# VectorE's loop written out, and two waits in another order, in a selective-scan layer

## The edit

VectorE's program calls its chunk body for every chunk with a plain number, so that it has no loop and no values from a register. In the even steps, which wait both for the clip of the step before and for a new pair of `xb`, the wait for the clip is now written first.

```diff
@@ -882,10 +882,10 @@
                         dve.wait_ge(decay_ready, k + 1)
                     if first and t == 0:
                         dve.wait_ge(silu_done, 5)
+                    if not (first and t == 0):
+                        dve.wait_ge(clipped, k * T + t)
                     if t % 2 == 0:
                         dve.wait_ge(x_bc, k * PAIRS + (t // 2 + 1))
-                    if not (first and t == 0):
-                        dve.wait_ge(clipped, k * T + t)
                     dve.scalar_tensor_tensor(out=w[:, :], in0=g[:, (t - 1) % RING, :], scalar=par[kp][:, 0, t:t + 1],
                                              in1=xb[t % XB][:, :], op0=ALU.mult, op1=ALU.add).then_inc(x_used, 1)
                     if has(k, 0, NCH - 3):
@@ -895,7 +895,8 @@
                     if has(k, 0, NCH - 3):
                         between(k, kp, (t, 1))
 
-            chunks(dve, one)
+            for k in range(-3, NCH):
+                one(k, k % 2)
```

## The program it belongs to

```python
xr, gate = jnp.split(x @ W_in.T, 2, axis=-1)
xr = xr + t_emb[:, None, :]
xc = conv4(xr) + b_conv                      # causal, 4 taps, per channel
xc = jax.nn.silu(xc)
xn = layernorm(xc) * ln_g + ln_b
Bm, Cm, dt = jnp.split(xn @ W_xproj.T, 3, axis=-1)
dt = jnp.tanh(dt @ W_dt.T + b_dt) * 0.01
Ad = 1.0 + dt * -jnp.tanh(A_log)
Bd = Bm * jnp.minimum(jnp.linalg.norm(xn, axis=-1, keepdims=True), 1.0)

def step(h, inputs):                         # 1024 steps, one after the other
    ad, bd, xt, ct = inputs
    h = jnp.clip(h * ad[:, :, None] + bd[:, :, None] * xt[:, None, :], -10.0, 10.0)
    return (h, jnp.einsum('bd,bdh->bh', ct, h))

y = scan(step) + D * xn
out = x + y * jax.nn.silu(gate) @ W_out.T
```

## Baseline

| | |
|---|---|
| time, median of 3 (lowest to highest) | 1611.79 us (1611.03 to 1614.73) |
| profiled execution: its own time, its span | 1612.18 us, 1610.4 us |
| granted TensorE clock, mean | 0.951 |
| TensorE busy | 1478.4 us, 92% |
| VectorE busy | 1345.3 us, 84% |
| ScalarE busy | 979.4 us, 61% |
| GpSimd busy | 910.1 us, 57% |
| multiply-add, 1024 times | 765.5 us busy, 748 ns each, 135.9 us idle ahead of it |
| clip, 1024 times | 524.1 us busy, 512 ns each, 25.8 us idle ahead of it |

### Profiler output for the unedited kernel

How to read it: one execution, slowest core, us unless ns; L and a number is a source line. 1 busy time by engine, 2 the same in 40 slices (tenths; PEclk the granted TensorE clock), 3 DMA queues, 4 the chain that set the end, 5 groups by cost and what they waited for, 6 DMA issues and landing times.

```text
span 1610.4 us, 32264 instructions
## 1 busy us (share of the span) xinstructions
PE 1478.4 (92%) x9824; PEld 900.2 (56%) x9824; DVE 1345.3 (84%) x2492; ACT 979.4 (61%) x2471; POOL 910.1 (57%) x793
## 2 busy tenths in 40 slices
PE   5478999989999999999999999998999899998884
PEld 4465656656555565655556565555666555654331
DVE  2228999979899898988989798988989799999993
ACT  3566766656667566656776566766667576674100
POOL 2345577646666665656667565664766566666111
PEclk8779999989999999999999999998999999999986
DMA  5212333332323333332333333233333323333300
GB/s 186 53 37 60 74 73 69 76 80 58 70 64 74 74 61 80 75 69 49 74 78 66 72 75 69 64 69 69 63 73 78 78 51 69 70 74 75 67 14 20
DMA packets 159975, 110.78 MB, mean 69 GB/s; under 512 B 74864, under 2 KB 142704, under 8 KB 159744
## 3 DMA queue, kind: packets, MB, share of 16 engines
q1 hardware_dynamic: 159872, 109.73, 30.3%
HBM read 32.10 MB, written 8.39 MB: 25 GB/s over the span
## 4 chain that ended last, share of the span: by engine, by line
DVE 54%; PE 26%; issue 13%; ACT 4%; DVEq 1%; POOL 1%; DMA 0%; SPq 0%; POOLq 0%; ACTq 0%
DVE w L889 28%; DVE g L894 23%; PE b_bank L338 8%; PE y_ps L378 4%; PE xb L363 3%; ACT taps L617 3%; PE o_ps L415 3%; PE o_ps L401 2%; PE a_bank L338 2%; PE a_bank L354 1%; PE o_ps L394 1%; DVE u L813 1%; DVEq L888 0%; DMA w_in_s<-w_in_d 0%; PE b_bank L426 0%
## 5 line engine op out<-in xcount | busy, mean ns | idle before, releaser
L889 DVE SCALAR_TENSOR_TENSOR w<-g,par,xb 128x512 f32<-128x512 f32 x1024 | 765.5, 748 | 135.9 <-PE xb L363 41.0
L894 DVE TENSOR_SCALAR g<-w 128x512 f32<-128x512 f32 x1024 | 524.1, 512 | 25.8
L338 PEld LDWEIGHTS b_bank<-x_t,w_in_s 128*128 128x128 f32 x2048 | 258.5, 198 | 91.5 <-issue 79.1
L617 ACT ACTIVATE taps<-b_bank,vec_s 128x128 f32<-128x128 f32 x1024 | 271.3, 414 | 51.4 <-PE b_bank L338 51.4
L338 PE MATMUL b_bank<-x_t,w_in_s 128*128 128x128 f32 x2048 | 284.8, 288 | 15.5 <-ACT taps L617 10.9
L378 PE MATMUL y_ps<-g,cw 128*32 128x512 f32 x2048 | 280.4, 620 | 6.3 <-DVE g L894 6.2
L401 PE MATMUL o_ps<-w_out_s,yg 128*128 128x512 f32 x512 | 278.4, 640 | 3.4 <-POOL yg L926 3.4
L363 PE MATMUL xb<-xs,uw 64*128 64x512 bf16 x1024 | 227.7, 441 | 56.0 <-DVE w L889 55.0
L221 POOL TENSOR_TENSOR cv<-taps 128x512 f32<-128x512 f32 x61 | 73.7, 1208 | 309.2 <-ACT xc L607 290.5
L363 PEld LDWEIGHTS xb<-xs,uw 64*128 64x128 bf16 x1024 | 73.2, 139 | 252.3 <-DVE w L889 160.3
L918 POOL TENSOR_TENSOR y_sum<-y_sum,d_xn 128x512 f32<-128x512 f32 x64 | 89.3, 1396 | 178.5 <-ACT y_sum L584 178.5
(11 more groups left out here) (105 smaller groups left out, 1670.5 us busy)
## 6 DMA issues: line engine op xcount, KB each, us to landing
xs<-parts SPq DMA_DIRECT2D x512, 128.0 KB
x_in<-x_d SPq DMA_DIRECT2D x32, 256.0 KB
x_gin<-x_d SPq DMA_DIRECT2D x32, 256.0 KB
uw<-u_turned SPq DMA_DIRECT2D x512, 4.0 KB
x_res<-x_d SPq DMA_DIRECT2D x32, 256.0 KB
out_d<-o_sb SPq DMA_DIRECT2D x32, 256.0 KB
w_in_s<-w_in_d SPq DMA_DIRECT2D x4, 512.0 KB, 7.5
w_in_s<-w_in_d SPq DMA_DIRECT2D x1, 2048.0 KB, 11.3
```

The costliest lines, as they stand in the source:

```text
L338: mm = pe.matmul(bank[:, TOK * s:TOK * s + TOK], w_in_s[:, c, col0 + chan(jh):col0 + chan(jh) + P], src[:, c, :], start=(c == 0), stop=(c ...
L617: last = act.activation(taps[quad][:, d, tap, :, HIST:HIST + T], b_bank[:, TOK * d:TOK * d + TOK].rearrange("p (b t) -> p b t", b=B), ACT. ...
L889: dve.scalar_tensor_tensor(out=w[:, :], in0=g[:, (t - 1) % RING, :], scalar=par[kp][:, 0, t:t + 1], in1=xb[t % XB][:, :], op0=ALU.mult, op ...
L894: dve.tensor_scalar(g[:, t % RING, :], w[:, :], LIM, -LIM, ALU.min, ALU.max).then_inc(clipped, 1)
```

## On the chip

Change in run time: -3.6%.

The kernel takes 1552.51 us after the change (1549.65 to 1553.02), against 1612.12 us before: a ratio of 0.9637, 95% interval 0.9615 to 0.966, or 59.6 us less.

The account below looks back on a forecast made before the run. The prediction took VectorE's serial chain of two operations per step as the bound. From 1611.8 us it took 46 us for the loop's halts and 20 us for the waits, giving 1546 us, 8 times in 10 between 1524 and 1568 us.

Parts of the forecast that it names:

- second term: Waits in VectorE's even steps: gap from clip to multiply-add falls 0.11 to 0.03 us, 36 us in all, 20 counted.
- First term: VectorE's loop: idle at eleven turn-backs, alternately about 5.3 and 3.4 us, together about 48 us, goes; 46 us counted.
- The estimate of 44.4 us per chunk without the halt: VectorE's loop: two chunks take about 93 us; less 4.3 us of stall, that is 44.4 us each.
- five written-out chunks: VectorE's chunks before the first turn-back, taken as written out: 44.5 us each, so stalled time is not caught up elsewhere.
- The side on which it could have ended otherwise: VectorE's straight program: thirteen halts of 4.5 us, TensorE swallowing the waits' gain, about 1623 us; slower by over 0.2%: 0.03.

## Looking back

### Why the prediction was right in the total and wrong in its second term

**The main cause is that VectorE no longer halts for its instructions in the loop.** VectorE does the scan's two operations in turn, a multiply-add and a clip, in a loop of 12 turns of two chunks (a chunk is 32 steps). Before the change it stood still at each of the eleven turn-backs from one turn to the next, for 5.2 and 3.0 us in turn, 46.6 us by the gaps in its timeline, while packets of instructions came in. That these halts are worth nearly the whole gain was shown by a kernel with the loop and the waits of before, in which only 64 idle instructions were put at the start of VectorE's program: 1555.1 us, against 1612.5 us before and 1552.5 us after the change. Its DMA view has no instruction packet between 350 and 1250 us, where the kernel before has 47. The Trainium skill, "Runtime: NRT & Kernel Launch", section "Instruction fetch mechanics", says that a taken branch whose target is outside the two pages of instructions held has to wait for a transfer; the runs agree, and add that the place of the loop decides.

**First term, the halts: 46 us predicted, right in kind and too small.** The prediction took eleven halts of about 4.3 us and counted them nearly one for one. With the loop written out and the old order of the waits kept the kernel gained 55.4 us, and with the loop only moved by 64 instructions 57.3 us. So there are 9 to 11 us beyond the 46.6 us of the halts themselves: about 6 us of them in chunks 3 to 26, those of the loop, which took 1112.9 us before and 1060.4 us with the moved loop, and 2 us in the last five chunks.

The traces put those 6 us down to TensorE, which falls behind after a halt. In the halt from 711.65 to 716.83 us it was busy for 3.31 of 5.18 us, and just behind, its granted clock was at the lower of its two levels, 1.2 GHz, for 10.2 us. In the kernel before:

```profile
core 0: us, PE busy (x) PEld busy (x) DVE busy (x) ACT busy (x) POOL busy (x), PEclk, DMA share, GB/s
711.65:716.83 5.18, 3.31 (x27) 1.79 (x25) 0.00 (x0) 3.68 (x9) 4.87 (x5) 1.00 0.55 112
717.20:727.40 10.20, 8.52 (x36) 5.37 (x36) 9.37 (x19) 2.90 (x5) 0.49 (x1) 0.50 0.56 112
```

The same happened behind each of the six longer halts, for 6.8 or 10.2 us, and behind none of the five shorter ones; in the kernels without halts the clock stays full from 135 to 1395 us. The same 16 products take 3.64 us in this stretch and 1.96 us at full clock 48 us later (chain of waits before, start us, us, what):

```profile
719.53 3.64 PE o_ps L415 x16
...
767.37 1.96 PE o_ps L415 x16
```

Eight steps behind each longer halt a multiply-add then waited once more for `xb`, the bank that TensorE fills, for 0.75 to 1.8 us, 7.7 us in the six turns. From 350 to 1250 us TensorE's products make up 264 of the 900 us of the chain of waits before the change, and none after it. So the prediction's premise that VectorE's two operations are nearly always the last thing waited for did not hold in the loop, and the sum left out what a halt costs through TensorE. How much of it the clock alone costs is not shown, since no run changed the clock by itself.

The estimate of 44.4 us per chunk without the halt was near: 44.2 us was measured. (Of the "five written-out chunks" that the prediction set beside it, two are the loop's first turn; they too have no halt ahead of them.) The reason given for the term, that a program without a branch has no such place, is true but too narrow: with the branch kept, both the moved loop and the loop with the new order of the waits (1550.6 us) ran without halts.

**Second term, the waits: 20 us predicted, about 3 to 5 us measured. This is the step that failed.** The gaps between a clip and the next multiply-add did fall, from 0.10 to 0.04 us in the even steps. The prediction made that 36 us of VectorE's time, supposed that TensorE would take back some of it by bringing pairs of `xb` late, and sized that part too small. With the halts gone, a chunk took 44.18 us with the old order and 44.21 us with the new one. TensorE is busy there for 798.5 of 800 us, so it sets the pace. When its output product was cut to a quarter, the chunk fell to 43.88 us; when GpSimd's work was cut by 188 us the chunk stayed at 44.19 us, and the chain of waits then lay on TensorE's products for 793 of 900 us. Chunks 3 to 26 together took 1060.4 to 1061.2 us in each of the four kernels without halts and with all their work, whatever the order of the waits. Only in the last five chunks, where TensorE has less to do, does the new order pay: 214.7 us with it and 218.4 us without. Between the loop written out alone (1557.1 us) and the whole change (1552.5 us) lie 4.6 us, and between the moved loop (1555.1 us) and the whole change 2.6 us, little more than the spread of the single runs.

**That the total came within 7 us of the forecast was in part luck.** The first term was 9 to 11 us too small and the second 15 to 17 us too large, and the two errors took each other back.

**How TensorE's pace reaches VectorE is not as predicted.** VectorE idles for `xb` for only 13.9 us in the whole run. The time came back as longer clips, 551.2 us against 524.1 us. One of them, in the timeline of VectorE and GpSimd after the change:

```profile
747.06 0.75 DVE L889 SCALAR_TENSOR_TENSOR w<-g,par,xb 128x512 f32<-128x512 f32 x1
747.84 1.29 DVE L894 TENSOR_SCALAR g<-w 128x512 f32<-128x512 f32 x1
...
749.17 0.75 DVE L889 SCALAR_TENSOR_TENSOR w<-g,par,xb 128x512 f32<-128x512 f32 x1
```

```profile
747.58 1.27 POOL L919 TENSOR_TENSOR y_sum<-y_sum,d_xn 128x512 f32<-128x512 f32 x1 [2.93 <-ACT y_sum L584]
748.93 1.35 POOL L927 TENSOR_TENSOR yg<-y_sum,gate 128x512 f32<-128x512 f32 x1
```

A clip takes 0.43 us when no GpSimd operation runs beside it (mean of 323 such clips after the change). This one starts 0.26 us after an operation of GpSimd and takes 1.29 us. GpSimd started it when ScalarE had copied a product of TensorE, so its time goes by TensorE's. The next chunk has the same, 44.19 us later: a clip of 1.31 us at 792.03 us. In chunks 8 to 23 the clip of that step takes 1.30 us in the mean, and 0.60 us with the loop written out and the old order of the waits. The Trainium skill, "SBUF — State Buffer", section "SBUF: two separate sides", has VectorE's operations in a mode with two ports and GpSimd's operations shut each other out of a shared pair of ports for a whole instruction. The timeline agrees in so far as the clip outlasts GpSimd's operation; but it ends 0.28 us behind it, sooner than the 0.43 us of a clip alone, so that it was shut out for the whole of it is not shown. That a VectorE which runs ahead of TensorE is put back in this way is argued from this timeline, not isolated: with GpSimd's work cut such clips stood in two steps of a chunk instead of one (1.25 and 1.42 us in the mean), and the pace stayed at 44.19 us.

**The side on which it could have ended otherwise** was a long straight program with halts of its own. It has none: 15 packets of instructions arrive between 350 and 1250 us, and no multiply-add after 135 us has more than 0.23 us of idle time ahead of it.

**Still open.** What keeps the chunk at 43.7 to 43.9 us once TensorE is relieved is for the most part VectorE's own chain, with clips of 1 us and more in it. Which arrangement of GpSimd's work would avoid them was not tried. Two places of the loop and two lengths were run, which doesn't tell by what rule a place is good or bad. The two kinds of halt (5.2 and 3.0 us), which come in turn although every turn of the loop is the same, were not explained.

### What to carry to other kernels

When an engine halts at the end of a loop's turn and the profile calls it "issue", look for instruction packets in that stretch. If there are some, try a shorter body or a moved start before writing the loop out: 64 idle instructions did here what 24 written-out chunks did. Count a halt for more than its own length where TensorE is nearly full, and look at TensorE's granted clock behind it: here 46.6 us of halts cost 55 to 57 us. Two cures for one halt don't add up, so run each alone before sharing the gain between them. And a gap that is shortened on an engine pays only as far as the next engine has room: read that from the busy time in the middle of the run, here 99.8% of TensorE.
